# Moving the twelve projections of a four-layer adapter and attention kernel ahead of its attention units

## The chip, the cores and the metric

The kernel runs on the 8 cores of one Trainium2 chip. Each core handles 4 of the 32 sequences and shares nothing with the others but HBM. The metric is the device time in microseconds (us) of the slowest core.

## The reference, cut to what matters

Four residual layers, one after the other, on x of 32 sequences x 32 tokens x 512 features, all in float32:

```python
x = x + ((x @ B[ad].T) @ A[ad].T)                # L0, rank 16, adapter by sequence
x = x + x @ weight[expert].T                     # L1, a full 512x512 expert by sequence
x = x + x @ W.T + 0.5 * (x @ lora_A[lab]) @ lora_B_w.T   # L2
q, k, v = x @ Wq.T, x @ Wk.T, x @ Wv.T           # L3: 32 query heads, 8 key heads, head size 128
q, k = rope(rmsnorm(q)), rope(rmsnorm(k))
k_all, v_all = concat(k_cache[pages], k), concat(v_cache[pages], v)   # 512 cached keys + 32 new
x = x + softmax(q @ k_all.T * SCALE + mask) @ v_all @ Wo.T
```

## The kernel before, in words

One core has B = 4 sequences of S = 32 tokens, that is 128 token rows. After the layers L0 to L2 come 12 projections (`project(m)`, written P0 to P11 here): m = 0, 1 are the K blocks, m = 2, 3 the V blocks, m = 4 to 11 the Q blocks, each of 512 columns and four 128x128 by 128x512 float32 matmuls. Their weights of 1 MB come through a ring of four buffers `w_in`: SyncE (SP) issues the load of block m once `proj_done` says that P(m-4) has run. The first four are issued when the first expert gathers have landed (`exp_in[0]`).

Each K or Q block n (0, 1 are K, 2 to 9 are Q, so n is m or m - 2) then goes through the normalisation and the rotation: ScalarE `square(n)`, VectorE `rotate(n)` (it ends with `r_sin` and the count `roped`), `add_halves` (VectorE for n < 4, GpSimd for the others), VectorE `scale_rotated(n)` (it ends with `r_out` and the count `rn_done`), TensorE `turn_qk(n)` (four transposes), ScalarE `store_qk(n)`, VectorE `split_q_low(n)` or `split_new_k_low(n)` (count `kn_lo_done`). High and low parts (`_hi`, `_lo`) are kept, since a float32 product is made of three fp32r ones.

There are 32 attention units s, 8 key heads for each of the 4 sequences. A unit is: `turn_k(s)` (TensorE turns the cached keys into a PSUM bank), `split_k_high(s)` on ScalarE (`k_hi`), `split_k_low(s)` on VectorE (`k_lo`), `scores(s)` (six matmuls), VectorE `reduce(s)` (`sm`), ScalarE `exponentials(s)` (`pr`), VectorE `normalise(s)`, TensorE `turn_p(s)` (five transposes), ScalarE `copy_pt(s)`, TensorE `values(s)`, ScalarE `o_high(s)`, VectorE `o_low(s)`. GpSimd puts the new keys behind the cached ones (`place_new_keys(s)`, count `kn_placed`) and issues the gathers of the paged cache: `gather_keys(b)` and `gather_values(b)`, 2 MB each, in rows of 16 KB, called K0, V0, K1, V1 and so on here. Last come the eight output blocks: w_in for m = 12 to 19, cast by ScalarE (`split_high(c)`, 32 casts), their low part by GpSimd or VectorE (`split_w_low`), and 96 matmuls into one bank.

The order on each engine is written out by hand, and each engine runs strictly in it. Before, units begin when six projections have run (PRELUDE = 6), and the six others stand between the first units:

```python
            for s in range(UNITS):
                if s == 0:
                    project(PRELUDE, amid=lambda: turn_qk(2))
```

GpSimd issues K0 when layer L2 is done (line 334) and V0 after the addition for block 4 (line 340). ScalarE makes the eight first casts of the output weights in the steps s = 27 to 34 of its loop, behind the exponentials where there are any (line 503).

Of the kernel before, what the change touches and what calls it, by code (L numbers as in the profile page):

```python
# [1005 lines left out]
```

## Time and profile before

| what | us |
|---|---|
| median of 3 runs (lowest, highest) | 220.45 (219.29, 221.21) |
| the profiled execution, its own time | 219.28 |
| its span on the slowest core, core 1 | 217.5 |
| spans of the cores 0 to 7 | 210.8, 217.5, 210.1, 215.7, 214.0, 216.7, 216.2, 215.2 |
| TensorE busy, share of the span | 193.0, 89% |
| VectorE, ScalarE, GpSimd busy | 129.9, 118.7, 53.4 |

The execution's own time lies 1.8 us above its span (start and end of the program). Times in the rows are counted from the span's start on core 1. PE is TensorE's matmul row, PEld its weight loads, DVE is VectorE, ACT ScalarE, POOL GpSimd, SPq the queue of SyncE. A float32 matmul is two records. In brackets behind a row stands how long the engine had been idle and what released it.

### The profile page before, as it was taken

The page shows a single profiled execution, that of the slowest core. Times are in us where ns is not written, and L with a number is a line of the kernel's source. Part 1 is how long each engine was busy: PE and PEld are TensorE (multiplying, and loading weights), DVE is VectorE, ACT ScalarE, POOL GpSimd, SP SyncE. Part 2 cuts the span into 40 slices and gives each one's busy share as a digit, 9 for nine tenths or more (in the row PEclk, how much of TensorE's full clock was granted, in tenths as well). Part 3 has the DMA queues.
Part 4 walks back from the last instruction along what each step waited for, and adds up shares of the span by engine and source line. Part 5 has one row for each costly group of instructions (what it writes and reads, how often), then busy time and mean ns, then how long its engine had stood idle before and what let it go on. Part 6 is the DMA issues. An engine that isn't in the chain of part 4 may idle for free.

```text
span 217.5 us, 3519 instructions; the slowest of 8 cores (210.1 to 217.5 us)
## 1 busy us (share of the span) xinstructions
PE 193.0 (89%) x1188; PEld 157.6 (72%) x1188; DVE 129.9 (60%) x340; ACT 118.7 (55%) x315; POOL 53.4 (25%) x110
## 2 busy tenths in 40 slices
PE   3683499998899499897999999999999999999994
PEld 3683128543445255574989999999999998999993
DVE  1070005083089784999797777777777758518880
ACT  2024010153166346763966777777777788757771
POOL 4750010100000530535321132103111126562220
PEclk9998569999999959999999999999999999999999
DMA  6998899699999992372828059923925500415901
GB/s 103 291 339 201 300 267 307 238 271 288 319 369 319 306 348 102 84 301 41 341 56 341 5 163 404 328 96 105 404 101 194 196 0 0 140 56 182 371 29 48
DMA packets 6769, 45.43 MB, mean 209 GB/s; under 512 B 960, under 2 KB 1600, under 8 KB 3040
## 3 DMA queue, kind: packets, MB, share of 16 engines
q1 hardware_dynamic: 4560, 24.13, 34.8%
q0 software_dynamic: 2048, 20.97, 27.4%
q8 instruction: 10, 0.16, 0.3%
q10 hardware_dynamic: 144, 0.10, 0.2%
q14 instruction: 7, 0.06, 0.1%
HBM read 44.41 MB, written 0.26 MB: 205 GB/s over the span
## 4 chain that ended last, share of the span: by engine, by line
PE 49%; DVE 11%; issue 4%; ACT 4%; ACTq 0%; DVEq 0%
PE ps L743 37%; PE ps L874 6%; PE ps L849 5%; DVE sm L654 2%; DVE qo_lo L678 2%; DVE r_out L632 1%; DVE k_lo L690 1%; ACT k_hi L436 1%; DVE r_cos L608 1%; DVE r_sin L608 1%; PE ps L835 1%; DVE stat L617 1%; ACT w_hi L474 1%; ACT sq_out L407 1%; ACT pr L445 1%
## 5 line engine op out<-in xcount | busy, mean ns | idle before, releaser
L743 PE MATMUL ps<-w_in,x_t 128*128 128x512 f32 x96 | 45.9, 619 | 3.1 <-DMA w_in<-in_l_w 1.9
L743 PE MATMUL ps<-pt,v_buf 128*128 128x128 f32 x320 | 41.0, 275 | 0.0
L743 PEld LDWEIGHTS ps<-pt,v_buf 128*128 128x128 f32 x320 | 38.2, 192 | 0.2 <-issue 0.2
L690 DVE TENSOR_TENSOR k_lo<-ps,k_hi 128x512 fp32r<-128x512 f32 x32 | 22.1, 690 | 19.1 <-ACT k_hi L436 19.1
L743 PEld LDWEIGHTS ps<-w_in,x_t 128*128 128x128 f32 x96 | 17.9, 199 | 20.7 <-issue 18.5
L454 ACT COPY pt<-ps 128x640 f32<-128x640 f32 x32 | 22.1, 691 | 8.1 <-PE ps L874 8.0
L654 DVE CUSTOM_DVE_ANT_0 sm<-ps,mask 128x544 f32<-128x544 f32 x32 | 22.9, 716 | 4.9 <-PE ps L743 3.4
L407 ACT ACTIVATE sq_out<-ps 128x128 f32<-128x128 f32 x40 | 11.1, 277 | 25.1 <-PE ps L743 24.1
L445 ACT ACTIVATE pr<-sm,sm_min 128x544 f32<-128x544 f32 x32 | 24.1, 753 | 0.4 <-DVE sm_min L654 0.4
L849 PE MATMUL ps<-consts_sb,k_buf 128*128 128x128 f32 x128 | 19.9, 279 | 3.7 <-DVE k_lo L690 3.7
L743 PE MATMUL ps<-k_hi,qo_hi 128*128 128x288 f32 x64 | 22.3, 348 | 0.7 <-DVE sm_min L654 0.3
L874 PE MATMUL ps<-consts_sb,pr 128*128 128x128 f32 x160 | 22.7, 273 | 0.0
L436 ACT CAST k_hi<-ps 128x512 fp32r<-128x512 f32 x32 | 18.4, 575 | 3.7 <-PE ps L849 3.7
L474 ACT CAST w_hi<-w_in 128x512 fp32r<-128x512 f32 x32 | 18.0, 617 | 3.3 <-PE ps L743 3.2
L666 DVE TENSOR_SCALAR pr<-pr,row_inv 128x544 f32<-128x544 f32 x32 | 18.6, 581 | 1.1
L849 PEld LDWEIGHTS ps<-consts_sb,k_buf 128*128 128x128 f32 x128 | 15.1, 144 | 5.7 <-DVE k_lo L690 5.0
L242 POOL TENSOR_TENSOR w_lo<-w_in,w_hi 128x512 fp32r<-128x512 f32 x11 | 14.5, 1327 | 19.0 <-ACT w_hi L474 19.0
L326 POOL CAST k_hi<-kn_hi 128x32 fp32r<-128x32 f32 x32 | 6.8, 212 | 49.4 <-PE ps L743 49.4
L874 PEld LDWEIGHTS ps<-consts_sb,pr 128*128 128x128 f32 x160 | 18.3, 140 | 0.4 <-DVE pr L666 0.2
L743 PE MATMUL ps<-k_lo,qo_hi 128*128 128x288 f32 x64 | 18.5, 289 | 0.0
L743 PE MATMUL ps<-k_hi,qo_lo 128*128 128x288 f32 x64 | 18.5, 289 | 0.0
L248 POOL TENSOR_TENSOR r_cos<-r_cos,r_sin 128x256 f32<-128x256 f32 x6 | 4.4, 727 | 53.0 <-DMA w_in<-in_l_w 30.0
(97 smaller groups left out, 318.6 us busy)
## 6 DMA issues: line engine op xcount, KB each, us to landing
w_in<-in_l_w SPq DMA_DIRECT2D x20, 1024.0 KB, 8.4
w<-in_l_w SPq DMA_DIRECT2D x1, 1024.0 KB, 11.6
v_buf<-v_tok SPq DMA_DIRECT2D x4, 128.0 KB, 5.6
w2a<-in_l_a SPq DMA_DIRECT2D x1, 320.0 KB, 6.2
x_t<-in_x_t SPq DMA_DIRECT2D x1, 256.0 KB, 3.5
w0b<-in_l_b SPq DMA_DIRECT2D x1, 256.0 KB, 4.8
w0a<-in_l_a SPq DMA_DIRECT2D x1, 256.0 KB, 4.9
out<-r_out SPq DMA_DIRECT2D x2, 128.0 KB, 1.8
```

The source lines that it names most:

```text
L242: ops.tensor_tensor(w_lo[:, q % 2, chunk(part)], w_in[:, (NPRO + q) % WRING, chunk(part)], w_hi[:, q % 2, chunk(part)].bitcast(F32), ALU.s ...
L407: nc.scalar.activation(sq_out[:], ps[:, PROJ[m], tile(h)], ACT.Square, accum_out=stat[:, n % 2, SQ, h:h + 1]).then_inc(sq_done, 1)
L436: nc.scalar.copy(k_hi[:, s % 2, 0:L], ps[:, KT_BANK]).then_inc(k_hi_done, 1)
L445: nc.scalar.activation(pr[:, s % 2, 0:KEYS], sm[:, s % 2], ACT.Exp, bias=sm_min[:, s % 2:s % 2 + 1], scale=-1.0, accum_out=row_sum[:, s % ...
L454: nc.scalar.copy(pt[:, s % 2], ps[:, PT_A:PT_B + 1].rearrange("p b n -> p (b n)")[:, 0:KPAD]).then_inc(pt_copied, 1)
L474: nc.scalar.copy(w_hi[:, q % 2, chunk(part)], w_in[:, m % WRING, chunk(part)]).then_inc(w_hi_done, 1)
L654: nc.vector.tensor_tensor_reduce(out=sm[:, p], in0=ps[:, 0:2].rearrange("p b n -> p (b n)")[:, SC:SC + KEYS], in1=mask[:, b % 2], scale=-S ...
L666: nc.vector.tensor_scalar(pr[:, p, 0:KEYS], pr[:, p, 0:KEYS], row_inv[:, p:p + 1], None, ALU.mult).then_inc(p_normed, 1)
L690: nc.vector.tensor_tensor(k_lo[:, s % 2, 0:L], ps[:, KT_BANK], k_hi[:, s % 2, 0:L].bitcast(F32), ALU.subtract).then_inc(k_lo_done, 1)
L743: return nc.tensor.matmul(o, lhsT, rhs, start=start, stop=stop)
L849: ins = nc.tensor.transpose(ps[:, KT_BANK, tile(c)], k_buf[b][:, c, tile(k)], ident)
L874: ins = nc.tensor.transpose(o, pr[:, s % 2, tile(c)], ident)
```

## The change

- TensorE: P0 to P9 run without a pause for units; unit 0 stands in front of P11 and unit 1 behind it, and K0 is turned in front of P10. The other stages of units 0 to 3 get an order of their own. Banks: P8 to P11 use the output and the sum bank in turn, and blocks 0 to 5 are turned into two banks in turn.
- Cached keys are turned into banks 2 and 3 in turn from unit 7 on, so `turn_k(s)` waits for `k_lo` of s - 2 and no longer of s - 1.
- The 16 matmuls that did nothing but keep TensorE busy ahead of the expert layer L1 are gone.
- DMAs of SyncE: the 1 MB of layer L2 (`w2`) is issued behind the wait for the expert gathers, the two norm vectors come as one array laid out for 128 partitions, and the first load of output weights waits for 4 units and no longer 8.
- GpSimd: the new keys of units 0 and 1 are placed first, then K0 is issued, V0 after the addition for block 5, and K1 after that for block 9; then the new keys of unit 2.
- ScalarE: the first eight casts of output weights stand behind the exponentials of units 14, 16, ... 28.

The diff, cut to its core:

```diff
+HI_AHEAD = 8
-        KT_BANK = 2
-        PROJ = [m % 4 for m in range(PRELUDE)] + [SUM_BANK, O_BANK, SUM_BANK, O_BANK, SUM_BANK, SUM_BANK]
-        TURN = [4, 5, 4] + [3] * (KB + QB - 3)
+        KT_BANK = [2] * 7 + [(2, 3)[s % 2] for s in range(7, UNITS)]
+        PROJ = [m % 4 for m in range(NPRO - 4)] + [O_BANK, SUM_BANK] * 2
+        TURN = [(PT_A, PT_B)[n % 2] for n in range(6)] + [3] * (KB + QB - 6)
@@ sync
+            sp.dma_start(w2b[0:R2], a["l2_b"]).then_inc(w2b_in, 16)
             sp.dma_start(w2a[:], a["l2_a"]).then_inc(w2a_in, 16)
+            sp.dma_start(norm_w[:], a["norms"]).then_inc(norm_in, 16)
+
+            sp.wait_ge(exp_in[0], 16 * B)
             sp.dma_start(w2[:], a["l2_w"]).then_inc(w2_in, 16)
-            sp.dma_start(w2b[0:R2], a["l2_b"]).then_inc(w2b_in, 16)
-            sp.dma_start(norm_w[:, 0], a["k_norm"].partition_broadcast(P)).then_inc(norm_in, 16)
-            sp.dma_start(norm_w[:, 1], a["q_norm"].partition_broadcast(P)).then_inc(norm_in, 16)
-            sp.wait_ge(exp_in[0], 16 * B)
...
-                    sp.wait_ge(pv_done, (HK, 2 * HK, SPLIT_FROM - 3, SPLIT_FROM - 1)[m - NPRO])
+                    sp.wait_ge(pv_done, (HK // 2, 2 * HK - 4, SPLIT_FROM - 3, SPLIT_FROM - 1)[m - NPRO])
@@ gpsimd
-            pool.wait_ge(l2_added, 2)
-            gather_keys(0)
-
-
-            pool.wait_ge(w_ready[(PRELUDE - 1) % WRING], 16 * ((PRELUDE - 1) // WRING + 1))
-            pool.wait_ge(roped, 5)
-            add_halves(nc.gpsimd, 4)
-            gather_values(0)
-
             pool.wait_ge(kn_lo_done, KB)
             place_new_keys(0)
             place_new_keys(1)
-            for n in range(5, KB + QB):
+            pool.wait_ge(w_ready[0], 32)
+            gather_keys(0)
+            for n in range(4, KB + QB):
                 pool.wait_ge(roped, n + 1)
                 add_halves(nc.gpsimd, n)
...
+                if n == 5:
+                    gather_values(0)
+            gather_keys(1)
+            place_new_keys(2)
+            gather_values(1)
@@ scalar, the loop over units
-                if s >= SPLIT_FROM + 3:
-                    split_high(s - SPLIT_FROM - 3)
+                if s % 2 == 0 and HK + 5 <= s < HK + 5 + 2 * HI_AHEAD:
+                    split_high((s - HK - 5) // 2)
@@ tensor, layer L1
                 if kc == 0:
-                    keep_warm(16)
                     pe.wait_ge(exp_in[0], 16 * B)
@@ tensor, the projections and the first units
-            for m in range(PRELUDE):
-                project(m)
+            for m in range(NPRO - 2):
+                project(m, amid=(lambda: turn_qk(m - 4)) if m >= KB + VB + 2 else None)
                 if m in (3, 4):
                     turn_qk(m - 3)
...
+            turn_k(0)
+            project(NPRO - 2, amid=lambda: turn_qk(6))
+            scores(0)
+            turn_k(1)
+            project(NPRO - 1, amid=lambda: turn_qk(7))
+            scores(1)
+            turn_k(2)
+            turn_qk(8)
+            turn_p(0)
+            scores(2)
+            turn_k(3)
+            turn_qk(9)
+            for s in range(3, UNITS):
+                if s > 3:
+                    scores(s)
+                turn_p(s - 2)
+                values(s - 3)
+                if s == 3:
+                    scores(3)
+                    turn_k(4)
                 if s + 2 < UNITS:
                     turn_k(s + 2)
```

TensorE around the first scores before: `w_in,x_t` are projections, `r_out` the turns of a Q block, `k_buf` those of cached keys, `k_hi` or `k_lo` with `qo_` the scores, `pr` the turns of the exponentials.

```order
L743 MATMUL ps<-k_hi,qo_hi 128x288 [waits q_lo_done,max_done,kn_placed,k_lo_done]
...
L849 MATMUL ps<-consts_sb,k_buf_59 128x128 [waits k_lo_done]
L849 MATMUL ps<-consts_sb,k_buf_59 128x128 x3
L743 MATMUL ps<-w_in,x_t 128x512 [waits roped,w_ready1]
L743 MATMUL ps<-w_in,x_t 128x512
L835 MATMUL ps<-consts_sb,r_out 128x128 [waits q_lo_done,rn_done]
L835 MATMUL ps<-consts_sb,r_out 128x128 x3
L743 MATMUL ps<-w_in,x_t 128x512 x2
L743 MATMUL ps<-k_hi,qo_hi 128x288 [waits q_lo_done,max_done,kn_placed,k_lo_done]
```

And now, from the end of P11 on (the scores of unit 1, then those of unit 2):

```order
L746 MATMUL ps<-w_in,x_t 128x512 x2
L746 MATMUL ps<-k_hi,qo_hi 128x288 [waits q_lo_done,max_done,kn_placed,k_lo_done]
...
L858 MATMUL ps<-consts_sb,k_buf_59 128x128 [waits k_lo_done]
L858 MATMUL ps<-consts_sb,k_buf_59 128x128 x3
L840 MATMUL ps<-consts_sb,r_out 128x128 [waits q_lo_done,rn_done]
L840 MATMUL ps<-consts_sb,r_out 128x128 x3
L886 MATMUL ps<-consts_sb,pr 128x128 [waits q_lo_done,p_normed]
L886 MATMUL ps<-consts_sb,pr 128x128 x4
L746 MATMUL ps<-k_hi,qo_hi 128x288 [waits q_lo_done,max_done,kn_placed,k_lo_done]
```

No projection stands between the scores of units 1 and 2 any more.

GpSimd before, from the addition for block 5 on (`k_hi<-kn_hi` and `k_lo<-kn_lo` place new keys):

```order
L248 TENSOR_TENSOR r_cos<-r_cos,r_sin 128x4x64 [waits roped]
L249 TENSOR_TENSOR r_cos<-r_cos,r_sin 128x4x64
L326 COPY k_hi<-kn_hi 128x32 [waits s_done]
L327 COPY k_lo<-kn_lo 128x32
L248 TENSOR_TENSOR r_cos<-r_cos,r_sin 128x4x64 [waits roped]
```

And now, from the addition for block 9 on:

```order
L247 TENSOR_TENSOR r_cos<-r_cos,r_sin 128x4x64 [waits roped]
L248 TENSOR_TENSOR r_cos<-r_cos,r_sin 128x4x64
L302 DMA k_buf_61<-in_k_rows,kv_idx 128x4096
L325 COPY k_hi<-kn_hi 128x32 [waits s_done]
L326 COPY k_lo<-kn_lo 128x32
L302 DMA v_buf_62<-in_v_rows,kv_idx 128x4096
```

The new keys of unit 2 are placed behind the last addition and behind the issue of K1.

ScalarE in units 14 and 15 now (`w_hi` is the cast of output weights, `k_hi` that of turned keys):

```order
L437 ACTIVATE pr,row_sum<-sm,sm_min 128x544 [waits p_turned,max_done]
L463 CAST w_hi<-w_in 128x512 [waits w_ready0]
L428 CAST k_hi<-ps 128x512 [waits s_done,kt_done]
L446 COPY pt<-ps 128x640 [waits pv_done,p_turned]
L452 CAST qo_hi<-ps 128x128 [waits pv_done]
L437 ACTIVATE pr,row_sum<-sm,sm_min 128x544 [waits p_turned,max_done]
L428 CAST k_hi<-ps 128x512 [waits s_done,kt_done]
```

Each of the eight casts stands between the exponentials of an even unit s and the key cast of unit s + 2.

## Rows read from the trace of the kernel before

**Rows 1.** The page: the span, and busy time, share and instructions of TensorE.

```profile
span 217.5 us, 3519 instructions; the slowest of 8 cores (210.1 to 217.5 us)
PE 193.0 (89%) x1188; PEld 157.6 (72%) x1188; DVE 129.9 (60%) x340; ACT 118.7 (55%) x315; POOL 53.4 (25%) x110
```

**Rows 2.** Timeline of TensorE, 0 to 100 us: start, us, instruction, idle time before.

```profile
24.82 6.57 PE L743 MATMUL ps<-w_exp,x_t 128*32 128x512 f32 x32 [6.58 <-DMA w_exp<-in_l_w,e_idx]
...
38.99 13.90 PE L743 MATMUL ps<-w_in,x_t 128*128 128x512 f32 x32
...
55.25 3.70 PE L743 MATMUL ps<-w_in,x_t 128*128 128x512 f32 x8 [1.92 <-DMA w_in<-in_l_w]
...
73.86 0.66 PE L849 MATMUL ps<-consts_sb,k_buf 128*128 128x128 f32 x4 [2.39 <-DVE k_lo L690]
```

**Rows 3.** Busy time by stretch of core 1, granted clock, DMA share, GB/s.

```profile
16.00:20.00 4.00, 2.24 (x15) 2.05 (x14) 0.00 (x0) 2.59 (x4) 0.00 (x0) 1.00 0.82 190
...
24.80:31.90 7.10, 6.58 (x33) 1.37 (x33) 0.00 (x0) 0.43 (x2) 0.34 (x1) 0.58 0.89 260
...
75.20:82.00 6.80, 6.15 (x15) 3.39 (x15) 5.44 (x11) 3.61 (x14) 1.70 (x4) 0.50 1.00 349
```

**Rows 4.** Timeline of TensorE: first scores matmul of unit 5, then all of unit 7.

```profile
106.22 0.38 PE L743 MATMUL ps<-k_hi,qo_hi 128*128 128x288 f32 x1
...
114.25 0.38 PE L743 MATMUL ps<-k_hi,qo_hi 128*128 128x288 f32 x1
...
115.64 1.28 PE L743 MATMUL ps<-pt,v_buf 128*128 128x128 f32 x10
116.76 0.60 PE L849 MATMUL ps<-consts_sb,k_buf 128*128 128x128 f32 x4
117.11 0.38 PE L743 MATMUL ps<-k_hi,qo_hi 128*128 128x288 f32 x1
```

**Rows 5.** First scores matmul of units 28 and 29, a cast of weights on ScalarE.

```profile
174.25 0.38 PE L743 MATMUL ps<-k_hi,qo_hi 128*128 128x288 f32 x1
...
175.00 0.61 ACT L474 CAST w_hi<-w_in 128x512 fp32r<-128x512 f32 x1
...
177.60 0.37 PE L743 MATMUL ps<-k_hi,qo_hi 128*128 128x288 f32 x1
```

**Rows 6.** DMA queues, 8 to 24.8 us: packets, MB, share; an issue to landing.

```profile
q0 software_dynamic: 714, 3.64, 69.5%
q1 hardware_dynamic: 468, 1.09, 24.4%
...
norm_w<-in_q_norm SPq DMA_DIRECT2D x1, 64.0 KB, 17.6
```

**Rows 7.** Timeline of ScalarE, VectorE and GpSimd, 58 to 80 us: a block's chain.

```profile
58.98 0.28 ACT L407 ACTIVATE sq_out<-ps 128x128 f32<-128x128 f32 x1 [4.99 <-PE ps L743]
...
61.27 0.68 DVE L608 TENSOR_TENSOR r_sin<-ps,rope_s 128x512 f32<-128x512 f32 x1
...
62.86 0.28 ACT L407 ACTIVATE sq_out<-ps 128x128 f32<-128x128 f32 x1 [1.26 <-PE ps L743]
...
65.92 0.68 DVE L684 TENSOR_TENSOR kn_lo<-ps,kn_hi 128x512 fp32r<-128x512 f32 x1
...
72.36 0.97 POOL L303 DMA_INDIRECT v_buf<-in_v_rows,kv_idx  x1
...
73.48 0.21 POOL L327 CAST k_lo<-kn_lo 128x32 fp32r<-128x32 f32 x1
...
78.77 0.72 POOL L249 TENSOR_TENSOR r_cos<-r_cos,r_sin 128x256 f32<-128x256 f32 x1
```

**Rows 8.** DMA queues, 48 to 52 us; issue of K0 to landing, us.

```profile
q0 software_dynamic: 44, 0.66, 51.5%
q1 hardware_dynamic: 48, 0.39, 45.0%
...
k_buf<-in_k_rows,kv_idx POOLq DMA_INDIRECT x1, 13.2
```

More of the change, by code:

```diff
@@ L435, in split_k_high @@
                     act.wait_ge(s_done, s - 1)
-                nc.scalar.copy(k_hi[:, s % 2, 0:L], ps[:, KT_BANK]).then_inc(k_hi_done, 1)
+                nc.scalar.copy(k_hi[:, s % 2, 0:L], ps[:, KT_BANK[s]]).then_inc(k_hi_done, 1)
             def exponentials(s):
@@ L484, in _ @@
             store_qk(2)
-            square(4)
-            store_qk(3)
+            for n in range(4, 7):
+                square(n)
+                store_qk(n - 1)
+            square(7)
             split_k_high(0)
-            for s in range(UNITS + 3):
+            store_qk(6)
+            square(8)
+            split_k_high(1)
+            store_qk(7)
+            exponentials(0)
+            square(9)
+            split_k_high(2)
+            store_qk(8)
+            copy_pt(0)
+            exponentials(1)
+            for s in range(2, UNITS + 3):
                 if s + 1 < UNITS:
                     split_k_high(s + 1)
-                if 1 <= s < HK - 2:
-                    store_qk(s + 3)
-                if s < STEPS - 1:
-                    square(s + 5)
-                if 2 <= s < UNITS + 2:
+                if s == 2:
+                    store_qk(9)
+                if 3 <= s < UNITS + 2:
                     copy_pt(s - 2)
-                if s == HK - 2:
-                    store_qk(s + 3)
                 if s >= 3:
@@ L502, in _ @@
                     exponentials(s)
-                if s >= SPLIT_FROM + 3:
-                    split_high(s - SPLIT_FROM - 3)
-            for c in range(UNITS - SPLIT_FROM, OB * KC):
+                if s % 2 == 0 and HK + 5 <= s < HK + 5 + 2 * HI_AHEAD:
+                    split_high((s - HK - 5) // 2)
+            for c in range(HI_AHEAD, OB * KC):
                 split_high(c)
@@ L689, in split_k_low @@
                 dve.wait_ge(k_hi_done, s + 1)
-                nc.vector.tensor_tensor(k_lo[:, s % 2, 0:L], ps[:, KT_BANK], k_hi[:, s % 2, 0:L].bitcast(F32),
+                nc.vector.tensor_tensor(k_lo[:, s % 2, 0:L], ps[:, KT_BANK[s]], k_hi[:, s % 2, 0:L].bitcast(F32),
                                         ALU.subtract).then_inc(k_lo_done, 1)
@@ L707, in _ @@
             split_q_low(2)
-            rotate(4)
-            split_q_low(3)
-            scale_rotated(4)
-            split_k_low(0)
-            for s in range(UNITS + 3):
-                if s + 1 < UNITS:
+            for n in range(4, 7):
+                rotate(n)
+                split_q_low(n - 1)
+                scale_rotated(n)
+            rotate(7)
+            split_k_low(0)
+            split_q_low(6)
+            scale_rotated(7)
+            reduce(0)
+            rotate(8)
+            split_k_low(1)
+            split_q_low(7)
+            scale_rotated(8)
+            normalise(0)
+            reduce(1)
+            rotate(9)
+            split_k_low(2)
+            split_q_low(8)
+            scale_rotated(9)
+            for s in range(2, UNITS + 3):
+                if s + 1 < UNITS and s > 2:
                     split_k_low(s + 1)
@@ L830, in turn_qk @@
                 if n == 3:
[L831 to L833 removed]
+                    pe.wait_ge(kn_lo_done, 2)
+                if n == 6:
+                    pe.wait_ge(roped, KB + 4)
+                elif n >= 4:
+                    pe.wait_ge(q_lo_done, n - KB - (n < 6))
                 for h in range(REP):
@@ L907, in add_output @@
                     ins.then_inc(y_done, 1)
-            for s in range(UNITS):
-                if s == 0:
-                    project(PRELUDE, amid=lambda: turn_qk(2))
-                    turn_k(0)
-                    project(PRELUDE + 1, amid=lambda: turn_qk(3))
-                    turn_k(1)
-                elif s < STEPS - 1:
-                    project(PRELUDE + 1 + s, amid=lambda: turn_qk(s + 3))
-                elif s < HK - 2:
-                    turn_qk(s + 3)
-                scores(s)
-                if s >= 2:
-                    turn_p(s - 2)
-                if s == HK - 2:
-                    turn_qk(s + 3)
-                if s >= 3:
-                    values(s - 3)
+            turn_k(0)
[10 more added lines that the diff above has]
+            turn_qk(9)
+            for s in range(3, UNITS):
+                if s > 3:
[5 more added lines that the diff above has]
+                    turn_k(4)
                 if s + 2 < UNITS:
```

59 lines of the change are left out of this document (22 added, 37 removed).

## The prediction

> **What bounds the kernel now.** I read the page's first lines, then the timeline of TensorE, then stretches, DMA queues and single chains. TensorE is busy for 193.0 of 217.5 us [rows 1], so the end is set by TensorE's work and by the places where it waits or runs at half clock. The reader is to see five of them. It stands idle 6.58 us until the expert gathers land at 24.8 us; its first projection starts at 38.99; it waits 1.92 for the weights of P4 and 2.39 for a low part of K [rows 2]. The expert layer runs at a mean clock of 0.58, and 75.2 to 82 us at 0.50, the 1.2 GHz level [rows 3]. From unit 7 on a unit takes 2.86 us with no gap: 0.85 scores, 0.54 turning P, 1.12 values, 0.35 turning K [rows 4]. Only the last units are longer [rows 5]. TensorE's work is the same in both kernels but for the 16 warming matmuls, so the sum is a sum of gaps. I call the start of P0 "p" and cut at the first scores matmul of unit 5, 106.22 us before [rows 4], 67.2 after p.
>
> **Up to P0: 5.6 us earlier.** Between 8 and 24.8 us the gather queue moved 3.64 MB and SyncE's queue 1.09 MB [rows 6]; nearly all of the latter is w2 and the small norm rows. Now w2 (1.05 MB) is issued behind the wait: at the 282 GB/s of that stretch (4.73 MB in 16.8 us) that is 3.7 us. The second norm vector took 17.6 us to land [rows 6], and in 16 to 20 us the engines were 0.82 busy for 190 GB/s [rows 3]. If that dip goes with the norm rows, 3.64 MB at some 330 GB/s from 8 us on are there at 19.0, which is 5.8 us earlier. Bounds: 3.7 (the dip stays) to 7 (349 GB/s as in [rows 3], from an earlier start). I take 5.8, since both causes are removed. w2 itself then lands about 7 us behind the gathers (exp1 and w2, 2.1 MB at 0.3 MB/us) and is needed some 9 behind them (the expert layer's 6.6, two copies and turns, L2's first products): hidden; without that cover each us late is a us. The warming matmuls: in spite of them the layer ran at 0.58. Fully at 1.2 GHz it gets 0.2 longer. So P0 starts 5.6 earlier, p = 33.4.
>
> The Trainium skill ("TensorE: Matmul & The Clock Gate", the section on HAM oscillation) has it that a wait long enough drops the clock again, so that the next burst starts slow; by that rule warming pays only right ahead of the work, and here 6.6 us of waiting lay between. The trace agrees (0.58), and the sum is the same.
>
> **P0 to P9: no gap.** Four projections take 13.9 us [rows 2], 3.42 each without the pipeline's end, and a block turned 0.44. Ten projections, six turned blocks and K of unit 0 make 37.3. A block's chain: squares start 0.2 after its projection ends, r_sin ends 3.1 after it (58.98 and 61.27 in [rows 7]), GpSimd's additions take 1.4 to 1.6, r_out 0.7: some 5.8, where TensorE comes for it 5.6 later. That is 0.6 in all. TensorE stands at turn_k(0) at p + 37.9. The 1.92 us wait for P4 goes, since no K0 gather runs beside its weights.
>
> **The transfers behind it: 4.0 us of waiting at P11.** K0 is now queued behind kn_lo_done = 2. kn_lo of block 1 ended 3.9 us behind P5 (62.86 less 0.2, and 65.92 + 0.6, in [rows 7]), so at p + 25.3; with two placements K0 goes out at p + 26. It took 13.2 us [rows 8], so it lands at p + 39.2, and P10 starts at p + 40 instead of 37.9. The load for P10 goes out at p + 25.6 and the one for P11 at p + 29.5. V0 follows K0 on the gather queue from p + 35 on. So at about p + 29 there are 6.3 MB to come: K0 and V0 (4.2) and two weight blocks (2.1). While a gather and a weight block share the engines, SyncE's queue got 0.39 MB of 1.05 in 4 us, 98 GB/s [rows 8]. Both queues then end together: 6.3 MB at 0.26 to 0.35 MB/us are 18 to 24 us, p + 47 to p + 53. I take p + 49 (0.32). P11 could have started at p + 45 (P10 with a turned block 3.9, scores 0.8, K 0.4). Bounds of this wait: 0 (the blocks get more than their share) to 8.
>
> The Trainium skill ("DMA: Bandwidth & Descriptors", on queues, rings and completion order) says that each DMA engine goes round its queues packet by packet. The row has 37% for the weight queue where its pieces are half as large as a gather's. By a strict third the block for P11 would land 1.5 us later and the sum be 1.5 larger.
>
> **From P11 to the scores of unit 5: 21.8 us for 13.9 us of work.** Let u be the start of P11. P11 with a turned block ends at u + 3.9; r_sin of block 9 3.1 later, u + 7.0. GpSimd then adds (two of 0.7 [rows 7], u + 8.5), issues K1 (0.97 [rows 7]) and only then places the new keys of unit 2 (0.4 to 0.5): u + 10.1. scores(2) waits for kn_placed = 3, while TensorE has run dry at u + 6.1 (scores 0.8, K 0.4, block 8 0.4, P 0.5): 4.0 idle. turn_p(1) waits for normalise(1), which stands on VectorE behind reduce(2), k_lo(3) and the low part of block 9: u + 14.0 against 11.75, 2.25 idle. turn_k(5) uses the same bank as turn_k(4) and waits for k_lo(4): 1.4 idle. With 0.2 more, scores(5) starts at u + 21.8. Before, such waits were filled by projections; none is left to fill them.
>
> **The clock: 5 us.** Before, a wait of 2.39 and a short one after it dropped the clock, and 6.8 us at 0.50 followed [rows 2, 3]. A wait of 4.0 ahead of P11 and one of 4.0 ahead of scores(2) should each do so. Half clock costs half of its time: the first 3.4 us of it 1.7, the second 6.8 us, 3.4. Bounds 0 and 9 (half clock from u on all the way). So scores(5) starts at 33.4 + 49 + 21.8 + 5.0 = 109.2, against 106.22, though p is 5.6 earlier.
>
> **Behind unit 5: 1.2 us more.** Before, unit 5 to unit 7 took 8.03 [rows 4] where two units and add_residual (eight records, 0.8) make 6.5: 1.5 less now. The casts: the one at 175.00 pushed the next scores from 2.86 to 3.35 us after the last ones [rows 5], 0.49, since exponentials, cast, k_hi, k_lo and reduce form a chain that has almost no slack. Before three casts hit such a chain (1.2). Now eight do, each followed by a unit without one, in which TensorE has no slack to win back: 8 x 0.49 = 3.9. Bounds: 0 (the slack is there) to 5 (0.62 a cast [rows 5]). The second bank for K frees turn_k, but scores wait for reduce, not for it: 0. Loading output block 12 earlier and V0, V1 later are hidden, the first by a ring slot that is free, the others by units that come later; if V0 were not there for values(0) at u + 15, that time would be added.
>
> **Sum.** -5.6 + (75.8 - 67.2 = 8.6) - 1.5 - 1.2 + 3.9 = +4.2 us on the profiled execution's 219.28 (span 217.5 and 1.8 around it): 223.5. The median of the runs lies 1.2 above that execution, so I forecast 224.6 us.
>
> **Rivals.**
> - The blocks for P10 and P11 come in time (the faster side). Gathers land at 17.8, P11 starts at p + 44.6, and the clock drops once. That is 1.2 + 4.4 + 1.6 less: -3.0, 217.4 us. For it: 349 GB/s in [rows 3] and cores 0 and 2 with their spans of 210.8 and 210.1 us. Against it: the 37% of [rows 8]. It decides if P11's block lands before p + 45.
> - The casts find slack: -3.9, so 220.7 us, within the noise. For it: ScalarE is 55% busy [rows 1]. Against it: [rows 5].
> - Half clock from u until all units are in step, and K0 later than 13.2 us (slower cores): 5 more, 229.6 us.
> - The early gathers don't come earlier than 21.1 (w2 alone): 2.1 more, 226.7.
>
> **How the numbers follow.** The forecast with the last rival beside it 0.42 (own range 221 to 228), blocks in time 0.25, casts free 0.18, long half clock 0.12; 0.03 for a gain that I don't see. A measurement of this kernel can tell about 1% from no change, 2.2 us. Faster by more: 0.27 (the second case and most of the unseen). Within: 0.25 (casts free, and 0.07 of the forecast's lower end). Slower: 0.48. The range holds eight in ten: 215 to 230.
>
> **What would show it.** After: the first expert matmul near 19 us and P0 near 33.4; a wait for w_in or k_buf ahead of P10 and P11 of 2 and 4 us; ahead of the third unit's scores about 4 us idle with GpSimd's k_lo copy as releaser; half clock after u; in units 16 to 30 every second unit 3.3 us long and the others 2.86. Wrong if P11 starts by p + 45 and scores(5) before 105, or if units 14 to 30 all take 2.86.

## The result and the profile after

The changed kernel took 225.47 us (median of 4 runs, 224.25 to 226.21) beside 220.26 us (4 runs, 219.29 to 221.21) for the kernel before: ratio 1.0231, 95% interval 1.0162 to 1.0300. The profiled execution took 226.04 us; its slowest core is core 7 with a span of 224.2 us. The mean span of the eight cores went from 214.53 to 221.22 us, 6.7 more; the profiled execution before took 219.28 us, so 226.04 is 6.8 more. Medians, ranges and ratios leave out executions in the chip's slower state (one die over 1% longer than the other at a lower clock, or over 1.5% above the fastest of the same kernel).

The page's first lines, to be set beside [rows 1]:

```profile
span 224.2 us, 3457 instructions; the slowest of 8 cores (218.7 to 224.2 us)
PE 190.6 (85%) x1156; PEld 154.9 (69%) x1156; DVE 128.7 (57%) x340; ACT 119.6 (53%) x315; POOL 53.7 (24%) x110
```

TensorE is busy 2.4 us less and the span is 6.7 us longer: the time went into waits. (Half clock hides in the busy time, since a matmul at half clock is busy for longer.) TensorE's timeline on core 7, 19 to 112 us, answers to [rows 2] and the first row of [rows 4]:

```profile
20.49 5.68 PE L746 MATMUL ps<-w_exp,x_t 128*32 128x512 f32 x32 [8.28 <-DMA w_exp<-in_l_w,e_idx]
...
33.75 13.90 PE L746 MATMUL ps<-w_in,x_t 128*128 128x512 f32 x32
...
77.20 1.12 PE L858 MATMUL ps<-consts_sb,k_buf 128*128 128x128 f32 x4 [5.13 <-DMA k_buf<-in_k_rows,kv_idx]
...
85.43 1.88 PE L746 MATMUL ps<-w_in,x_t 128*128 128x512 f32 x4
...
95.92 0.37 PE L746 MATMUL ps<-k_hi,qo_hi 128*128 128x288 f32 x1 [4.15 <-POOL k_lo L326]
...
100.98 1.33 PE L886 MATMUL ps<-consts_sb,pr 128*128 128x128 f32 x5 [2.01 <-DVE pr L663]
...
108.06 0.66 PE L858 MATMUL ps<-consts_sb,k_buf 128*128 128x128 f32 x4 [1.40 <-DVE k_lo L687]
...
111.64 0.38 PE L746 MATMUL ps<-k_hi,qo_hi 128*128 128x288 f32 x1
```

The reader is to see P0 5.2 us earlier than before on the slowest core, then one wait for K0 at turn_k(0), no wait ahead of P11 (85.43 has no bracket), and the three waits behind P11. scores(5) stands at 111.64.

The columns of the next view are those of [rows 3] (busy us of each engine, granted clock, DMA share, GB/s):

```profile
16.00:20.00 4.00, 0.00 (x0) 0.00 (x0) 0.43 (x3) 3.53 (x6) 0.00 (x0) 1.00 1.02 311
...
75.30:82.10 6.80, 4.90 (x11) 2.73 (x12) 0.69 (x1) 0.59 (x1) 1.26 (x2) 0.54 0.91 313
95.80:106.00 10.20, 8.07 (x37) 7.70 (x38) 2.69 (x6) 1.91 (x4) 2.69 (x8) 0.53 0.87 258
24.00:80.00 56.00, 49.45 (x191) 25.34 (x184) 31.14 (x86) 21.53 (x91) 9.55 (x15) 0.96 0.95 306
```

The dip to 190 GB/s is gone. After each long wait TensorE runs at the 1.2 GHz level: nearly all of 75.3 to 82.1 and of 95.8 to 106.0. The last row says that the DMA engines are 0.95 busy at 306 GB/s from 24 to 80 us. The same stretch of core 1 before reads

```profile
24.00:80.00 56.00, 49.06 (x194) 24.68 (x195) 27.04 (x77) 17.98 (x73) 6.64 (x13) 0.90 0.95 300
```

so in both kernels the DMA engines are nearly full over this stretch, with some 17 MB moved in it. GpSimd between the addition for block 9 and the issue of V1, on core 7:

```profile
93.63 0.72 POOL L248 TENSOR_TENSOR r_cos<-r_cos,r_sin 128x256 f32<-128x256 f32 x1
94.50 0.95 POOL L302 DMA_INDIRECT k_buf<-in_k_rows,kv_idx  x1
95.45 0.22 POOL L325 CAST k_hi<-kn_hi 128x32 fp32r<-128x32 f32 x1
95.61 0.20 POOL L326 CAST k_lo<-kn_lo 128x32 fp32r<-128x32 f32 x1
```

scores(2) starts 0.1 us after the last of these ends. In the steady units one cast of output weights is followed by late scores (ScalarE and TensorE, units 17 and 18, beside [rows 5]):

```profile
148.04 0.61 ACT L463 CAST w_hi<-w_in 128x512 fp32r<-128x512 f32 x1
...
150.65 0.37 PE L746 MATMUL ps<-k_hi,qo_hi 128*128 128x288 f32 x1 [0.25 <-DVE sm_min L651]
```

The list of waits of TensorE on core 7 sums them up: eight short ones (the fifth line), one behind each cast.

```profile
PE ps L746 <- DMA w_exp<-in_l_w,e_idx: 8.3, 1, 8.3
PE ps L858 <- DMA k_buf<-in_k_rows,kv_idx: 5.1, 1, 5.1
PE ps L746 <- POOL k_lo L326: 4.1, 1, 4.1
PE ps L746 <- DMA consts_sb<-in_consts: 3.7, 1, 3.7
PE ps L746 <- DVE sm_min L651: 2.0, 8, 0.3
PE ps L886 <- DVE pr L663: 2.0, 1, 2.0
```

### The profile page after: what moved, and what is told of

The parts are those of the page before. It is cut to its first block, busy times and chain, and to the rows that moved or that the text cites. A ratio compares the mean times of both kernels' runs of the same rounds, so it can differ in the third digit from the quotient of the medians.

```text
span 224.2 us, 3457 instructions; the slowest of 8 cores (218.7 to 224.2 us)
## 1 busy us (share of the span) xinstructions
PE 190.6 (85%) x1156; PEld 154.9 (69%) x1156; DVE 128.7 (57%) x340; ACT 119.6 (53%) x315; POOL 53.7 (24%) x110
## 4 chain that ended last, share of the span: by engine, by line
PE 46%; DMA 7%; ACT 6%; DVE 6%; issue 5%; POOL 2%; ACTq 0%; DVEq 0%
PE ps L746 36%; DMA k_buf<-in_k_rows,kv_idx 7%; PE ps L886 6%; PE ps L858 4%; DVE sm L651 3%; ACT k_hi L428 2%; ACT w_hi L463 2%; ACT pr L437 2%; PE ps L840 1%; DVE r_out L629 1%; DVE r_sin L605 1%; DVE k_lo L687 1%; ACT qo_hi L419 1%; POOL k_buf L302 0%; DVE r_cos L605 0%
## 5 line engine op out<-in xcount | busy, mean ns | idle before, releaser
L746 PE MATMUL ps<-w_in,x_t 128*128 128x512 f32 x96 | 44.9, 614 | 0.0
L746 PE MATMUL ps<-pt,v_buf 128*128 128x128 f32 x320 | 42.1, 280 | 0.0
L746 PEld LDWEIGHTS ps<-pt,v_buf 128*128 128x128 f32 x320 | 39.3, 196 | 0.2 <-issue 0.2
L858 PE MATMUL ps<-consts_sb,k_buf 128*128 128x128 f32 x128 | 20.7, 287 | 6.5 <-DMA k_buf<-in_k_rows,kv_idx 5.1
L886 PE MATMUL ps<-consts_sb,pr 128*128 128x128 f32 x160 | 23.5, 279 | 2.0 <-DVE pr L663 2.0
L858 PEld LDWEIGHTS ps<-consts_sb,k_buf 128*128 128x128 f32 x128 | 15.9, 148 | 7.8 <-DMA k_buf<-in_k_rows,kv_idx 6.0
L241 POOL TENSOR_TENSOR w_lo<-w_in,w_hi 128x512 fp32r<-128x512 f32 x11 | 15.0, 1391 | 18.4 <-ACT w_hi L463 18.4
L746 PEld LDWEIGHTS ps<-k_hi,qo_hi 128*128 128x128 f32 x64 | 12.4, 194 | 8.9 <-issue 8.8
```

What stands on the lines that cost most here:

```text
L241: ops.tensor_tensor(w_lo[:, q % 2, chunk(part)], w_in[:, (NPRO + q) % WRING, chunk(part)], w_hi[:, q % 2, chunk(part)].bitcast(F32), ALU.s ...
L746: return nc.tensor.matmul(o, lhsT, rhs, start=start, stop=stop)
L858: ins = nc.tensor.transpose(ps[:, KT_BANK[s], tile(c)], k_buf[b][:, c, tile(k)], ident)
L886: ins = nc.tensor.transpose(o, pr[:, s % 2, tile(c)], ident)
```

## The sections of all kernels, mean of the eight cores

Cores differ by several us in one execution, so the sections of each profile were averaged over all eight cores. The marks are first instructions on TensorE: of the expert layer, of P0, turn_k(0), and the scores S0 to S31; "end" is TensorE's last matmul. "To S0" counts from turn_k(0). Microseconds.

| kernel | set | expert | P0 | P0 to turn_k(0) | to S0 | S1 to S2 | S2 to S5 | P0 to S5 | S5 to S31 | S31 to end |
|---|---|---|---|---|---|---|---|---|---|---|
| before | - | 25.27 | 38.74 | 27.34 | 7.28 | 5.07 | 18.28 | 64.59 | 77.80 | 29.94 |
| after | - | 19.98 | 33.14 | 42.33 | 6.06 | 7.02 | 15.04 | 75.50 | 78.92 | 30.20 |
| after_again | 2 | 19.49 | 32.88 | 42.24 | 5.86 | 7.02 | 14.89 | 75.07 | 78.90 | 30.20 |
| a_k0_early | 1 | 19.56 | 33.05 | 41.34 | 3.91 | 7.08 | 15.01 | 72.40 | 78.90 | 31.25 |
| a_place_first | 1 | 19.66 | 33.10 | 43.94 | 4.60 | 4.66 | 14.71 | 72.97 | 78.91 | 31.24 |
| a_casts_back | 1 | 19.56 | 32.94 | 44.02 | 5.17 | 7.02 | 15.05 | 76.32 | 76.39 | 31.12 |
| b_dma | 1 | 19.53 | 31.81 | 29.70 | 7.25 | 5.06 | 18.29 | 67.52 | 77.81 | 31.17 |
| a_three | 2 | 19.54 | 32.90 | 41.35 | 3.91 | 4.66 | 14.06 | 69.05 | 75.33 | 30.20 |
| a_warm | 2 | 19.33 | 32.52 | 41.92 | 3.95 | 7.03 | 12.08 | 70.04 | 78.92 | 30.21 |
| b_dma_casts | 2 | 19.38 | 31.54 | 30.00 | 7.36 | 5.06 | 18.29 | 67.24 | 76.92 | 30.20 |
| a_keep_warm | 3 | 19.61 | 31.81 | 44.55 | 5.23 | 7.02 | 14.53 | 76.43 | 78.91 | 31.44 |
| a_one_bank | 3 | 19.45 | 33.00 | 44.68 | 4.99 | 7.02 | 14.94 | 76.70 | 78.92 | 31.44 |
| a_best | 3 | 19.51 | 31.80 | 42.10 | 4.04 | 4.61 | 12.87 | 68.96 | 75.32 | 31.46 |
| b_w2_late | 3 | 21.40 | 34.14 | 29.19 | 7.20 | 5.07 | 18.28 | 65.77 | 77.81 | 31.38 |

The kernels of a set ran on the same chip. In sets 1 and 3, and in no other profile here, TensorE was granted 0.81 for up to 15 us at a time. With it "S31 to end" is 0.9 to 1.4 us longer in every kernel. "P0 to turn_k(0)" is some 2 us longer in the kernels that wait for K0 there, but not in one that waits for w_in on the way: with the same K0 edit, a_k0_early took 41.34 with the 0.81 and waited 1.3 us for w_in in the mean, and a_three took 41.35 without it and waited 2.7. So kernels are compared within a set.

## The experiments

The theory was: the new order makes TensorE wait for K0, for GpSimd's placement and for the clock, and the casts cost 0.49 each. The main rival was that the DMA engines bound the first 80 us in any order, so that a cured wait comes back elsewhere.

**K0 issued earlier.**

```diff
+            pool.wait_ge(w_ready[0], 32)
+            gather_keys(0)
             pool.wait_ge(kn_lo_done, KB)
             place_new_keys(0)
             place_new_keys(1)
-            pool.wait_ge(w_ready[0], 32)
-            gather_keys(0)
```

> The changed kernel with one move on GpSimd: the issue of K0 (with its wait for the weights of P4) stands ahead of the wait for kn_lo_done and of the first two placements, so it goes out near p + 12 instead of p + 26.7. Theory (the late issue of K0 is what TensorE pays for ahead of P10): turn_k(0) has no wait for k_buf where core 7 had 5.13 us, and the half clock behind it goes too: 5 to 8 us less than the changed kernel's 225.5, 218 to 220. Rival (the DMA engines are the limit all along, the bytes only change places): the gather takes its 2 MB out of the weight loads, P5 to P8 wait for w_in by 2 to 4 us, and the time falls by 1 to 3 us, 222.5 to 224.5.

Measured: 224.53 us (222.33 to 224.82), ratio to before 1.0242 (1.0160 to 1.0325), which the interval can't tell from the changed kernel. The sections can. TensorE on core 2:

```profile
58.71 1.98 PE L746 MATMUL ps<-w_in,x_t 128*128 128x512 f32 x4 [1.56 <-DMA w_in<-in_l_w]
```

No core waits for k_buf at turn_k(0), but six of eight now wait 0.7 to 2.6 us for w_in and the two others less, as the rival has it. Against a_casts_back on the same chip, turn_k(0) comes 2.7 us sooner after P0, and 1.3 go because the way from turn_k(0) to S0 runs at full clock (3.91). P0 to S5 is 3.9 shorter. That lies below the theory's 5 to 8 and above the rival's 1 to 3: both work at once.

**The keys of unit 2 placed earlier.**

```diff
                 if n == 5:
                     gather_values(0)
+                elif n == 8:
+                    place_new_keys(2)
             gather_keys(1)
-            place_new_keys(2)
```

> The changed kernel with place_new_keys(2) behind the addition for block 8 instead of behind the addition for block 9 and the issue of K1. Theory (GpSimd's order costs the wait ahead of scores(2)): scores(2) comes at u + 7.9, bound by k_lo(2) on VectorE, instead of u + 10.5, and turn_p(1) some 2.4 earlier as well; the wait falls from 4.15 to about 1.5 us, 2.4 less in time, 223. Theory with the clock: the shorter wait keeps TensorE at 2.4 GHz, so the 10.2 us of half clock behind it go too, 3 to 5 us more, 218 to 220. Rival (VectorE's chain through block 9 sets it, not GpSimd): the wait only moves to turn_p(1), 225 to 226.

Measured: 225.61 us (224.69 to 226.09), ratio 1.0267 (1.0193 to 1.0340). TensorE's waits on core 5:

```profile
94.45 0.40 PE L747 MATMUL ps<-k_hi,qo_hi 128*128 128x288 f32 x1 [1.74 <-DVE k_lo L688]
...
96.56 1.11 PE L841 MATMUL ps<-consts_sb,r_out 128*128 128x128 f32 x4 [0.65 <-DVE r_out L630]
...
99.74 1.33 PE L887 MATMUL ps<-consts_sb,pr 128*128 128x128 f32 x5 [2.06 <-DVE pr L664]
```

GpSimd is no longer a releaser; S1 to S2 is 4.66 instead of 7.02, the 2.4 us expected, with VectorE's k_lo as the next to be late. The larger gain expected of the clock did not come: S2 to S5 is only 0.3 shorter, since three waits of 0.65 to 2.06 are left.

**The casts put back.**

```diff
+                if c == 0:
+                    act.wait_ge(pv_done, SPLIT_FROM)
...
-                if s % 2 == 0 and HK + 5 <= s < HK + 5 + 2 * HI_AHEAD:
-                    split_high((s - HK - 5) // 2)
+                if s >= SPLIT_FROM + 3:
+                    split_high(s - SPLIT_FROM - 3)
```

> The changed kernel with the first eight casts of output weights back in the steps 27 to 34 of ScalarE's loop, as before. Theory (a cast behind the exponentials delays the next scores by its length in each of eight units): the units 16, 18 to 30 take 2.86 instead of 3.35 us (-3.9), the last units lengthen as before (+1.2): 2.7 less, 222.8. Rival (casts are free and the longer units come from something else, such as a shared port or the second K bank): every second unit stays at 3.35, and the time is 225.5 or up to 1.2 more.

Measured: 225.79 us (224.99 to 228.00), ratio 1.0301 (1.0210 to 1.0392). The time shows no gain, but the changed kernel itself was not run on this chip, and 0.81 makes times of two chips unfit to be compared, as after_again (below) made clear. In the profile the units 16 to 28 all take 2.86 us, and S5 to S31 is 76.39 against 78.91 in a_place_first of the same set: 2.5 us, where the theory has 2.7. The rival that casts are free falls.

**The early DMA part alone, in the old order.** The kernel before with the change's lines for w2, w2b and the norm rows only.

```diff
+            sp.dma_start(w2b[0:R2], a["l2_b"]).then_inc(w2b_in, 16)
             sp.dma_start(w2a[:], a["l2_a"]).then_inc(w2a_in, 16)
-            sp.dma_start(w2[:], a["l2_w"]).then_inc(w2_in, 16)
...
+            sp.dma_start(norm_w[:], a["norms"]).then_inc(norm_in, 16)
             sp.wait_ge(exp_in[0], 16 * B)
+            sp.dma_start(w2[:], a["l2_w"]).then_inc(w2_in, 16)
```

> The kernel before with the early DMA part alone: w2 behind the wait for the expert gathers, both norm rows as one 128-row array, w2b first. Theory: the gathers land near 20 us instead of 24.8 and P0 starts near 33.6 to 34 instead of 38.99; nothing behind it gives that back, so 5 us less than before, 215.3. Rival (the early start is lost again, since K0 and the weights of P4 and later blocks come no earlier than the DMA engines let them): P0 is earlier, the wait at P4 grows from 1.92 to 4 or more, and the time is 217 to 219.

Measured: 215.63 us (215.10 to 217.78), ratio 0.9832 (0.9742 to 0.9921): faster than both kernels, though the interval leaves open whether by 2%. The expert layer on core 1:

```profile
19.99 3.64 PE L742 MATMUL ps<-w_exp,x_t 128*32 128x512 f32 x32 [1.62 <-DMA w_exp<-in_l_w,e_idx]
```

P0 comes at 31.8 in the mean, 6.9 us earlier than before and 1.3 earlier than in the changed kernel, and the layer takes 3.64 us where the changed kernel's takes 5.68. That was not in my sum; a_keep_warm tests it. Of the 6.9 us, 4.0 are left at S5 (31.81 + 67.52 against 38.74 + 64.59). TensorE does not wait longer for w_in than in the kernel before (1.3 us in the mean in both), so here the lower clock is the likeliest taker. But on a chip without 0.81 (b_dma_casts below) the waits for w_in are 2.8 us, and S5 comes at 98.8 us instead of 99.3. So most of the loss is there with and without the 0.81, as the rival has it. That 215.6 us came so near to the 215.3 expected is in part luck: the start gained more than expected and part of it was given back.

**The changed kernel again, on the chip of set 2.**

> The changed kernel itself, unchanged, beside the others on this chip. The kernels of the first set had granted clocks of 0.81 for 10 to 15 us twice in their profiles, which the changed kernel's own profile had not. If that goes with the chip, it shows here too, and the changed kernel takes 226 to 227.5 beside a kernel before of 219.5, so that the first set's kernels really were 1 to 4 us faster than it. If it went with the edits, this one has none and takes 225.5.

Measured: 225.25 us (224.17 to 225.74) beside a kernel before of 218.6: ratio 1.0273 (1.0224 to 1.0323). Its profile has no 0.81. So that level does not come with the edits: a_three and a_warm, on this chip, have none either. It goes with the chip, or with the time of the set, as each chip was used in one set only. The expectation's 226 to 227.5 for the changed kernel on the first set's chip stays untested.

**Three edits together.** K0 and the placement as above, and the casts in another place on ScalarE:

```diff
                 if 3 <= s < UNITS + 2:
                     copy_pt(s - 2)
+                if s % 2 == 0 and HK + 5 <= s < HK + 5 + 2 * HI_AHEAD:
+                    split_high((s - HK - 5) // 2)
                 if s >= 3:
                     o_high(s - 3)
                 if s < UNITS:
                     exponentials(s)
-                if s % 2 == 0 and HK + 5 <= s < HK + 5 + 2 * HI_AHEAD:
-                    split_high((s - HK - 5) // 2)
```

> The changed kernel with three edits: K0 issued ahead of the wait for kn_lo_done, place_new_keys(2) behind the addition for block 8, and each of the eight early casts between the copy of P and the copy of the output on ScalarE (0.42 us idle there in a steady unit) instead of behind the exponentials. Theory (the three costs stand side by side in the sum): -3 to -5 for K0's wait, -2.4 for the placement, -3 for the casts (0.49 a cast becomes 0 to 0.2), and less half clock: 214 to 218. Rival (they cover one another, as K0's wait did in the first set, where the median hardly moved): 221 to 223.

Measured: 215.95 us (215.60 to 217.51), ratio 0.9885 (0.9829 to 0.9940), 9.3 us below after_again on the same chip. The theory stands. ScalarE in unit 16 on core 5:

```profile
138.69 0.69 ACT L447 COPY pt<-ps 128x640 f32<-128x640 f32 x1 [0.25 <-PE ps L887]
139.28 0.62 ACT L464 CAST w_hi<-w_in 128x512 fp32r<-128x512 f32 x1
139.81 0.27 ACT L453 CAST qo_hi<-ps 128x128 fp32r<-128x128 f32 x1
139.97 0.76 ACT L438 ACTIVATE pr<-sm,sm_min 128x544 f32<-128x544 f32 x1
...
141.55 0.69 ACT L447 COPY pt<-ps 128x640 f32<-128x640 f32 x1 [0.26 <-PE ps L887]
142.67 0.27 ACT L453 CAST qo_hi<-ps 128x128 fp32r<-128x128 f32 x1 [0.42 <-PE ps L747]
```

The cast fills the 0.42 us in which ScalarE otherwise waits, and the exponentials start no later. Scores of units 15, 16 and 17 on TensorE:

```profile
134.25 0.38 PE L747 MATMUL ps<-k_hi,qo_hi 128*128 128x288 f32 x1
...
137.11 0.38 PE L747 MATMUL ps<-k_hi,qo_hi 128*128 128x288 f32 x1
...
139.97 0.38 PE L747 MATMUL ps<-k_hi,qo_hi 128*128 128x288 f32 x1
```

All are 2.86 apart: the same eight casts cost nothing here (S5 to S31 is 3.6 us shorter than in after_again). The rival shows in one place again: P0 to turn_k(0) is only 0.9 us shorter, since all eight cores wait 1.4 to 3.9 us for w_in instead. Core 5:

```profile
61.66 3.15 PE L747 MATMUL ps<-w_in,x_t 128*128 128x512 f32 x4 [2.24 <-DMA w_in<-in_l_w]
```

**The early DMA part with casts in the gap, in the old order.** The kernel of b_dma with the same place for the casts (s = 14, 16 to 28) and none in the steps 27 to 34.

> The kernel before with the early DMA part and with the eight casts in the steps 14, 16 to 28, between the copy of P and the copy of the output, and none in the steps 27 to 34. Theory (a cast of 0.61 us costs only what the 0.42 us gap does not hold, and the last units no longer wait for casts): units all 2.86 to 3.0, the last four units 1.2 shorter: 0 to 1.2 below the 215.6 of the early DMA part alone. Rival (any cast ahead of the exponentials pushes the chain by its whole length as one behind them does): every second unit 3.35, 218.

Measured: 212.75, 216.11, 216.35 and 216.51 us. In the last three the slowest core took 214.3 to 214.7 us where it took 210.9 in the first, and no ratio is given. In the profile the units are 2.84 to 2.86 from 8 to 30 except one of 4.22 (unit 23, on one core), where before the last three took 3.23 to 3.35. Casts in the gap are free in the old order too; whether the kernel beats a_three is open.

**The clock.**

```diff
+            def warm(n, bank, free):
+                pe.wait_ge(roped, free)
+                for _ in range(n):
+                    mm(ps[:, bank, 0:P], ident, ident, True, True)
...
+            warm(14, 0, 3)
             turn_k(0)
...
+            warm(16, O_BANK, KB + 7)
             scores(2)
             turn_k(3)
             turn_qk(9)
+            warm(7, O_BANK, KB + 7)
```

> The changed kernel with matmuls of the identity by itself in three of TensorE's waits: 14 ahead of turn_k(0), 16 ahead of scores(2), 7 ahead of turn_p(1), each some 0.22 us, into banks that are free there; nothing reads them. The waits stay as long as they are. Theory (the idle time drops the clock, and half clock costs half of its time in TensorE's work): no half clock behind turn_k(0) and scores(2), turn_k(0) to scores(0) 3.9 us instead of 5.7 to 6.6, scores(2) to scores(5) 11.3 instead of 15: 5 us less than the changed kernel on the same chip. Rival (the clock falls for another reason, or TensorE is not the bound there): no change, or up to 1 us more.

Measured: 219.51 us (218.96 to 221.41, 10 runs), ratio 1.0057 (1.0020 to 1.0093), 5.7 us below after_again on the same chip. The two stretches on core 4:

```profile
75.00:82.00 7.00, 5.68 (x27) 3.73 (x28) 2.71 (x7) 2.23 (x8) 1.25 (x2) 1.00 0.91 324
92.40:104.50 12.10, 10.01 (x83) 9.38 (x83) 6.32 (x17) 5.38 (x13) 3.28 (x10) 1.00 0.91 262
```

Both are at the 2.4 GHz level. turn_k(0) to S0 is 3.95 (5.86 in after_again), S2 to S5 is 12.08 (14.89). The waits themselves are as before, so the price of the clock is measured apart from theirs: 1.9 us behind turn_k(0) and 2.8 behind scores(2), 4.7 in all. The other 0.3 of the 5.0 us in P0 to S5 stand ahead of turn_k(0), and P0 is 0.4 earlier; the edit gives no reason for either. The rival falls.

**All of it.** a_three with `keep_warm(16)` back ahead of the expert layer and `warm(6, ...)` and `warm(7, ...)` at scores(2) and turn_p(1).

> The kernel with the three edits (K0 earlier, placement earlier, casts in the gap) and warming matmuls as well: the 16 of before ahead of the expert layer, 6 ahead of scores(2), 7 ahead of turn_p(1); their results are not read. Theory (clock and waits add up): 2.0 us from the expert layer at full clock and 2 to 3 us between scores(2) and scores(5) off the 216.3 of the three edits: 211.5 to 213. Rival (the DMA engines, busy from 24 to 80 us, set when TensorE gets to K of unit 0, so an earlier P0 only waits longer for w_in): only the second part, 213.5 to 214.5.

Measured: 216.78 us (216.09 to 217.63), ratio 0.9863 (0.9807 to 0.9920). Neither number of the expectation came in: against before it is 0.2% better than a_three, within both intervals. S2 to S5 fell from 14.06 to 12.87 and P0 from 32.90 to 31.80, as meant. But P0 to turn_k(0) is 42.10 against 41.35, and S31 to end 31.46 against 30.20. Two stretches of core 6 show one cause:

```profile
36.00:50.50 14.50, 14.50 (x32) 6.28 (x31) 6.28 (x20) 5.26 (x21) 0.96 (x1) 0.81 0.89 295
195.00:207.00 12.00, 12.00 (x47) 12.00 (x47) 8.41 (x15) 8.36 (x17) 2.87 (x2) 0.81 0.49 176
```

Here TensorE is busy without a pause and granted 0.81, so it loses directly. Behind S31 that costs 1.3 us, as in a_keep_warm and a_one_bank (31.44 both). Ahead of turn_k(0) the rival is at work as well: a_best waits 1.0 us for w_in in the mean and a_three 2.7, so part of the lower clock only fills waits; and a_best reaches turn_k(0) at 73.9 us, where a_three is at 74.3 and a_k0_early, with the same 0.81, at 74.4, though P0 is 1.1 and 1.25 us earlier. What the kernel takes on a chip without 0.81 was not run, so how much each costs stays open.

**The warming matmuls ahead of the expert layer.**

```diff
                 if kc == 0:
+                    keep_warm(16)
                     pe.wait_ge(exp_in[0], 16 * B)
```

> The changed kernel with the 16 warming matmuls ahead of the expert layer put back, as before. They end near 18.3 us, and the gathers land near 19.5. Theory (the long idle time, 8.3 us, is why the expert layer runs at half clock in the changed kernel): the expert layer takes 3.6 us instead of 5.0 to 6.3, so P0 starts 1.5 to 2 us earlier. In the whole time either the same 2 us, 223.3, or, if the DMA engines set when K0 is there, nothing: the wait for k_buf grows by 2 us, 225. Rival (my forecast's view that the matmuls do nothing): 5.0 to 6.3 us as without them.

Measured: 226.59 us (226.52 to 227.52), ratio 1.0298 (1.0236 to 1.0360), and 2.0 us below a_one_bank on the same chip, which differs from the changed kernel only in something that proved to be worth nothing. The expert layer takes 3.6 to 3.8 us on four cores and 5.3 on one. On the three others its first 24 records of 32 take 2.78, as on core 1 of b_dma with its 3.64, and then it waits 0.4 to 1.1 for the last gathers; P0 comes at 31.8 instead of 33.0. The matmuls are worth 1.2 us of P0, a little under the 1.5 to 2 expected, and the start is not lost at turn_k(0) (44.55 against 44.68). My forecast's 0.2 falls.

**One bank for K.**

```diff
-        KT_BANK = [2] * 7 + [(2, 3)[s % 2] for s in range(7, UNITS)]
+        KT_BANK = [2] * UNITS
...
-                elif s < 7:
-                    pe.wait_ge(k_lo_done, s)
                 else:
-                    pe.wait_ge(k_lo_done, s - 1)
+                    pe.wait_ge(k_lo_done, s)
```

> The changed kernel with K turned into one bank in all units, turn_k waiting for the low part of the unit just before as in the kernel before. Theory (scores wait for the reduce and not for turn_k, so the second bank is worth 0): units 2.86 and 3.35 as in the changed kernel, 225.3. Rival (the second bank does shorten the units with a cast, since turn_k no longer waits for k_lo): the cast units get longer by 0.2 or more each, 227.

Measured: 228.60 us (228.45 to 230.21), ratio 1.0412 (1.0349 to 1.0475). The time alone would speak for the rival, but the units are 2.84 to 2.86 and 3.35 to 3.36 as in the changed kernel and S5 to S31 is 78.92 in both: the second bank is worth 0. The surplus over the changed kernel stands in P0 to S5 (1.2 us) and behind S31 (1.2), where the kernels are the same, on a chip with the 0.81.

**w2 alone moved.** The kernel before with w2 behind the wait and the norm rows as before.

> The kernel before with w2 alone moved behind the wait for the expert gathers; the norm rows are loaded as before. Theory (two causes, 3.7 us for w2 and 2.1 for the dip that goes with the norm rows): the gathers land 3.7 us earlier than before, near 21.3 (mean of the cores), the dip to some 190 GB/s stays. Rival (the norm rows alone hold the engines, or w2 alone does): 24 to 25, or 19.6.

Measured: 216.54 us in its one run. The gathers land at 21.4 us in the mean (25.3 before, 19.5 in b_dma): 3.9 us for w2 and 1.9 for the norm rows. The dip moved with them, from 16 to 20 us to 12 to 16 us, where the small rows now run (core 1):

```profile
12.00:16.00 4.00, 3.54 (x17) 3.54 (x18) 3.33 (x9) 0.47 (x3) 1.92 (x2) 1.00 0.94 228
16.00:20.00 4.00, 1.89 (x17) 1.69 (x16) 0.36 (x2) 3.06 (x4) 0.00 (x0) 1.00 1.00 343
```

One more thing is to be seen in the table: its P0 is 2.3 us later than b_dma's, but its S5 only 0.6 later (34.14 + 65.77 against 31.81 + 67.52). Most of an earlier start is spent waiting for the next blocks.

## Why the prediction was right, and where it missed

**Up to P0.** Forecast 5.6 earlier; in the mean of the cores it is 5.6. The two causes are 3.9 and 1.9 us (forecast 3.7 and 2.1). The term for the warming matmuls was mis-sized: I let them cost 0.2, since in the kernel before they ended 6.6 us ahead of the gathers. With the gathers 5.3 us earlier they would have ended just ahead of them, and are worth 1.2 to 1.3. That warming pays only right ahead of the work held; I applied it to the old distance and not to the new one. The Trainium skill ("TensorE: Matmul & The Clock Gate", on HAM oscillation) has it that a long enough wait drops the clock again; the traces agree, with 6.57 us for the layer behind a wait of 6.58 and 3.64 behind one of 1.62 (core 6 of a_keep_warm is an exception, with 5.34 behind 1.93).

**P0 to P9.** No wait for transfers was forecast, and 0.6 us in all for the chain of a block; two gaps of 0.25 and 0.27 us came, both for r_out.

**The transfers.** This is the step that failed in its parts. I had K0 land 13.2 us after its issue, as before, for a wait of 2.1, and then P11's weights late by 4.0. K0 took 14.5 to 16.7 us, turn_k(0) waited 2.9 to 5.1 (4.0 in the mean), and P11 waited for nothing, since that wait gave its block time to come. I had let the sharing of the queues delay the weight block but not the gather. From 66 to 78 us the gather queue moved 2.64 MB and SyncE's 1.10:

```profile
q0 software_dynamic: 177, 2.64, 70.3%
q1 hardware_dynamic: 144, 1.10, 28.4%
```

The weight queue had 29% of the bytes, below the 37% of [rows 8] that the forecast took to hold here as well. The sum of both waits, 6.1 forecast, was 4.0 in the mean and 5.1 on core 7.

**From P11 to scores(5).** Forecast idle times 4.0, 2.25 and 1.4; measured 4.15, 2.01 and 1.40, each with the releaser named. a_place_first shows that the first is GpSimd's order and not its speed.

**The clock.** Forecast 5, in two pieces of 1.7 and 3.4; a_warm measures 1.9 and 2.8, and 5.7 in the whole time.

**Behind unit 5.** Forecast 1.2 more; 1.4 in the mean. a_casts_back gives 2.5 us for moving the casts (forecast 3.9 less 1.2), and a_three shows that all eight cost 3.6, in their place and not as such.

**The sum.** Forecast +4.2 us; the medians give +5.2 and the profiled executions +6.8. The medians lie nearer because the profiled execution before was 1.0 us faster than its median and the one after 0.6 slower. Slowest core against slowest core, the section P0 to S5 was forecast at 75.8 against 67.2 and took 77.9 on core 7 (111.64 less 33.75), so 2.1 more. In the mean of the cores it took 75.5, but the mean before was 64.6, so the loss in this section is 10.9, not 8.6. That 75.5 lies so near to 75.8 is luck in part. The two waits for transfers were put 2.1 us too high, and against that TensorE's work was counted some 1.9 us too short. (This is an estimate: 75.5 less waits of 12.1 and some 5.1 for the clock leaves 58.3, where the forecast less 14.4 and 5.0 leaves 56.4.)

**The rivals.** "Blocks in time" is half right: P11 waited for no weights, but every core waited for K0, and P11 started at p + 50 in the mean instead of p + 44.6. "Casts free" falls for the place that they had. "Long half clock" came in part: K0 did take longer than 13.2 us, and half clock lasted about 10 us in a row behind P11 on cores 2, 6 and 7, less on the others. "Gathers no earlier than 21.1" falls; it is what w2 alone gives (21.4).

## What to carry to other kernels

Work that is pulled together to run without pause needs its data sooner and leaves nothing to fill later waits. Look first whether the DMA engines are full over the stretch (0.95 here in both kernels), and then for the waits that the moved work used to cover; the early loads without the new order were worth 1.7%. Even mended, the new order did not beat the old one: with early loads, the old order reaches S5 at 99.3 us (b_dma) and 98.8 (b_dma_casts), the new one at 102.0 (a_three) and 100.8 (a_best). An operation on an engine with slack costs its full length in the chain and nothing a step away, where the engine waits anyway: read the idle time between its neighbours, not its busy share. Take sections from all cores before a forecast is set against one.
